# Moving the corrections and the addition of softplus from VectorE to GpSimd in a state-space scan

### What is the reference?

```python
dt = jax.nn.softplus(jnp.einsum('blr,dr->bld', dt, dt_proj_w) + dt_proj_b)
A = -jnp.exp(A_log)
deltaA = jnp.exp(dt[..., None] * A)
deltaBx = dt[..., None] * Bm[:, :, None, :] * x[..., None]

def step(h, xs):
    dA, dBx, C = xs
    h = dA * h + dBx
    y = jnp.einsum('bdn,bn->bd', h, C)
    return (h, y)
```

### What does the change do?

For nine half batches GpSimd makes the two corrections and the addition; VectorE keeps the product with x. Each of them has a step (the number in `POOL_SOFTPLUS`): GpSimd waits for the logarithm and for all scans before that step, and VectorE's product with x stands behind the scans of that step. For the first halves that is q = 3, as before; for the second halves it is q = 5, where it was q = 6. ScalarE makes 1+e and then takes 1 from it, which is one operation more. ScalarE's wait for the product with x is now one for the addition, and for the product of four half batches earlier. GpSimd does this work between two gathers of its list.

```diff
+POOL_SOFTPLUS = {(1, 0): 3, (1, 1): 5, (2, 0): 11, (2, 1): 13, (3, 0): 19, (3, 1): 21, (6, 1): 45, (7, 0): 51, (7, 1): 53}
+AFTER_X = {6: [(1, 0)], 8: [(1, 1)], 15: [(2, 0)], 17: [(2, 1)], 23: [(3, 0), (3, 1)]}
+AFTER_R = {4: [(6, 1)], 10: [(7, 0)], 12: [(7, 1)]}
...
                 if n:
-                    act.wait_ge(u_ready, n)
+                    act.wait_ge(dt_done, n)
+                if b >= 2:
+                    act.wait_ge(u_ready, n - 3)
...
-                nc.scalar.activation(lost[:, :], logs[:, 0, :], ACT.Identity, bias=1.0).then_inc(sum_ready, 1)
+                if (b, h) in POOL_SOFTPLUS:
+                    link(nc.scalar.activation(lost[:, :], logs[:, 0, :], ACT.Identity, bias=1.0))
+                    nc.scalar.activation(lost[:, :], lost[:, :], ACT.Identity, bias=less[:, 0:1]).then_inc(sum_ready, 1)
+                else:
+                    nc.scalar.activation(lost[:, :], logs[:, 0, :], ACT.Identity, bias=1.0).then_inc(sum_ready, 1)
...
+            def times_x(b, h):
+                dve.wait_ge(dt_done, 2 * b + h + 1)
+                nc.vector.tensor_tensor(u[:, b % 2, h, :], dt[:, b % 2, h, :], xT[:, h, b * L:(b + 1) * L],
+                                        ALU.mult).then_inc(u_ready, 1)
...
-                    if q in (3, 6):
-                        softplus(b + 1, (q - 3) // 3)
+                    for h in range(HALF):
+                        if (b + 1, h) in POOL_SOFTPLUS:
+                            if i == POOL_SOFTPLUS[b + 1, h]:
+                                times_x(b + 1, h)
+                        elif q == 3 + 3 * h:
+                            softplus(b + 1, h)
...
+            link = Chain(pool, pool_chain)
+
+            def softplus(b, h):
+                n = 2 * b + h
+                pool.wait_ge(ln_ready, n + 1)
+                pool.wait_ge(scanned, 2 * POOL_SOFTPLUS[b, h])
+                link(nc.gpsimd.tensor_tensor(lost[:, :], lost[:, :], logs[:, 0, :], ALU.subtract))
+                link(nc.gpsimd.tensor_tensor(lost[:, :], logs[:, 1, :], lost[:, :], ALU.subtract))
+                nc.gpsimd.tensor_tensor(dt[:, b % 2, h, :], dt[:, b % 2, h, :], lost[:, :], ALU.add).then_inc(dt_done, 1)
...
             gather_x(e + self.AHEAD)
+            for b, h in AFTER_X.get(e + self.AHEAD, ()):
+                softplus(b, h)
```

More of the change, by code:

```diff
@@ L335, in scan_stage @@
         lost = spare.sb("lost", [P, L])
+        less = spare.sb("less", [P, 1])
         logs = s.sb("logs", [P, 2, L])
@@ L370, in scan_stage @@
         yT_ready = s.sem("yT_ready")
+        pool_chain = s.sem("pool_chain")
         beside.scanned, beside.u_ready = scanned, u_ready
@@ L596, in vector_steps @@
             nc.vector.tensor_scalar(negA[:, :, :], negA[:, :, :], -1.0, None, ALU.mult).then_inc(neg_A, 1)
+            nc.vector.memset(less[:, :], -1.0)
             nc.vector.memset(dA[:, :, :, 0:1], 0.0).then_inc(cleared, 1)
@@ L621, in softplus @@
                 nc.vector.tensor_tensor(dt[:, b % 2, h, :], dt[:, b % 2, h, :], lost[:, :], ALU.add).then_inc(dt_done, 1)
-                dve.wait_ge(dt_done, n + 1)
-                nc.vector.tensor_tensor(u[:, b % 2, h, :], dt[:, b % 2, h, :], xT[:, h, b * L:(b + 1) * L],
-                                        ALU.mult).then_inc(u_ready, 1)
+                times_x(b, h)
             def gate(b):
@@ L699, in _ @@
         def _(pool):
-            for _ in beside.pool(pool):
+            link = Chain(pool, pool_chain)
[6 more added lines that the diff above has]
+                nc.gpsimd.tensor_tensor(dt[:, b % 2, h, :], dt[:, b % 2, h, :], lost[:, :], ALU.add).then_inc(dt_done, 1)
+            for _ in beside.pool(pool, softplus):
                 pass
@@ L1224, in sync, with pool @@
             sp.wait_ge(self.stored2[i], 16 * (E0 // 2))
-    def pool(self, pool):
+    def pool(self, pool, softplus):
         nc, r = self.nc, self.r
@@ L1300, in pool @@
             gather_r(e + self.AHEAD)
+            for b, h in AFTER_R.get(e + self.AHEAD, ()):
+                softplus(b, h)
             yield
```

### What does the profiler show before the change?

How to read it: one execution, slowest core, us unless ns; L and a number is a source line. 1 busy time by engine, 2 the same in 40 slices (tenths; PEclk the granted TensorE clock), 3 DMA queues, 4 the chain that set the end, 5 groups by cost and what they waited for, 6 DMA issues and landing times. The chain is left out here.

```text
span 1535.1 us, 21878 instructions
## 1 busy us (share of the span) xinstructions
PE 1315.2 (86%) x7552; PEld 903.8 (59%) x7560; DVE 1235.4 (80%) x2263; ACT 849.8 (55%) x2090; POOL 665.2 (43%) x600
## 2 busy tenths in 40 slices
PE   6968797879889757999985793689999999999997
PEld 5534344434434336888875562556767677777676
DVE  6668999989988999999985568668887555577767
ACT  5357667566788864656542565743554444443452
POOL 0027566314788746636526562059400221246200
PEclk9988999989978968999996897899999999999999
DMA  6003455453334314545535110300020233113101
GB/s 220 1 26 111 132 141 150 128 147 107 92 118 143 115 42 124 147 131 149 145 82 178 38 30 2 112 1 1 1 56 4 60 108 90 31 32 48 20 15 42
DMA packets 75891, 127.31 MB, mean 83 GB/s; under 512 B 11758, under 2 KB 38606, under 8 KB 75174
## 3 DMA queue, kind: packets, MB, share of 16 engines
q1 hardware_dynamic: 56326, 75.04, 16.3%
q0 software_dynamic: 19456, 50.88, 12.7%
HBM read 85.51 MB, written 40.37 MB: 82 GB/s over the span
## 5 line engine op out<-in xcount | busy, mean ns | idle before, releaser
L672 DVE TENSOR_TENSOR_SCAN sc_st<-sc_dA,sc_st 128x1024 f32<-128x1024 f32 x128 | 286.4, 2278 | 0.0
L2109 DVE COPY at_pT<-at_p_t 128x512 f32<-128x512 f32 (+1 forms) x192 | 109.4, 599 | 132.4 <-PE at_p_t L2002 132.3
L2060 ACT ACTIVATE at_pr<-at_p_s,at_nmx 128x512 f32<-128x512 f32 (+3 forms) x256 | 131.5, 527 | 131.0 <-DVE at_nmx L2086 130.9
L1235 POOL DMA_INDIRECT g_state<-xn_scratch,moe_tab x96 | 126.9, 1322 | 167.0 <-POOLq L99 102.0
L444 ACT ACTIVATE sc_dA<-sc_dt,g_state 128x511 f32<-128x511 f32 x256 | 168.9, 709 | 7.3 <-DVE sc_st L672 5.3
L1981 PE MATMUL at_p_s<-att_xaT,at_qT 128*128 128x512 f32 (+3 forms) x512 | 171.9, 458 | 0.0
L2015 PEld LDWEIGHTS at_p_o<-at_V,at_pT 128*128 128x128 f32 x1280 | 152.3, 192 | 29.6 <-issue 28.8
L650 DVE TENSOR_TENSOR sc_st<-sc_st,sc_p_bc 128x1024 f32<-128x1024 f32 x128 | 155.1, 1212 | 14.7 <-PE sc_p_bc L501 14.6
L640 DVE TENSOR_TENSOR sc_st<-sc_u,sc_p_bc 128x1024 f32<-128x1024 f32 x128 | 154.5, 1208 | 8.3 <-PE sc_p_y L532 8.0
L1275 POOL DMA_INDIRECT g_state<-r_scratch,moe_tab x96 | 121.4, 1264 | 85.6 <-PE e_bank L1374 58.7
L2015 PE MATMUL at_p_o<-at_V,at_pT 128*128 128x128 f32 x1280 | 153.7, 275 | 1.8 <-DVE g_state L2099 1.8
(11 more groups left out here) (294 smaller groups left out, 2643.5 us busy)
## 6 DMA issues: line engine op xcount, KB each, us to landing
y_scratch<-g_state SPq DMA_DIRECT2D x24, 768.0 KB, 5.2
g_state<-W SPq DMA_DIRECT2D x48, 256.0 KB, 5.4
r_scratch<-g_state SPq DMA_DIRECT2D x16, 512.0 KB, 4.1
y_scratch<-g_state SPq DMA_DIRECT2D x24, 192.0 KB, 2.9
xn_scratch<-g_state SPq DMA_DIRECT2D x16, 256.0 KB, 4.7
g_state<-x SPq DMA_DIRECT2D x4, 512.0 KB, 6.8
g_state<-xn_scratch SPq DMA_DIRECT2D x8, 256.0 KB, 6.6
g_state<-x SPq DMA_DIRECT2D x1, 2048.0 KB, 11.5
```

The source lines that it names most:

```text
L672: nc.vector.tensor_tensor_scan(st[:, m % RS, :, :].rearrange("p a b -> p (a b)"), dA[:, m % 4, :, :].rearrange("p a b -> p (a b)"), st[:, ...
L1235: nc.gpsimd.indirect_dma_start(out=self.xg[:, e % 4, h, :], out_offset=None, in_=self.xn_rows, in_offset=bass.IndirectOffsetOnAxis(ap=r.ta ...
L2060: ins = nc.scalar.activation(pr[:, n % 2, bank, c:c + K], p_s[:, bank, c:c + K], ACT.Exp, bias=nmx[:, n % 2, i:i + 1], accum_out=sums[:, n ...
L2109: v.tensor_copy(pT[:, n % 2, part, 0:cols], p_t[:, PT_BANK[part], 0:cols]).then_inc(pT_ready, 1)
```

### How long did it take before?

| | |
|---|---|
| median time, 3 runs | 1531.38 us (1530.76 to 1531.54) |
| the profiled execution's own time, and its span | 1536.95 us, 1535.1 us |
| VectorE busy over the span | 1235.4 us (80%) |
| TensorE busy over the span | 1315.2 us (86%) |
| ScalarE busy over the span | 849.8 us (55%) |
| GpSimd busy over the span | 665.2 us (43%) |
| the 128 scans on VectorE | 286.4 us, mean 2278 ns |
| the 256 products that read PSUM on VectorE | 155.1 us and 154.5 us, mean 1212 and 1208 ns |

### What was predicted before the run?

The prediction took VectorE to bound the scan stage. Nine half batches losing 0.7 us each, about 6 us, less 1 to 2 us from TensorE's idle time, gave 1531.4 + 4.5 = 1536 us, range 1515 to 1544 us.

### Faster or slower?

Change in run time: +0.81%.

| | median | ratio to the kernel before, with its 95% interval |
|---|---|---|
| before | 1531.46 us (1530.76 to 1534.15, 4 runs) | |
| changed | 1544.3 us (1542.91 to 1546.22, 4 runs) | 1.0081 (1.0064 to 1.0099) |

The change makes the kernel 0.81% slower, about 12.4 us. The profiled execution of the kernel before took 1536.95 us, some 5 us above its median, so the two spans, 1535.1 and 1544.4 us, show less than the timed runs do. It was timed the same (ratio 0.9999), and its span is 1532.2 us.

A forecast was written before the change was run, and what follows sets the result against it.

The forecast's parts named there:

- VectorE sets the pace: Scan stage: VectorE is busy 92.4 of 95 us late in it, so work removed or waits added there move the end.
- About 19 us taken from VectorE: Nine half batches: two corrections and an addition leave VectorE, 2.1 us each with gaps, 19 us in all.
- The logarithm comes too late for GpSimd's work to fit beside the products: Before the scans: GpSimd needs 3.7 us, but only about 0.9 us on average remains after the logarithm.
- GpSimd is shut out by the scans: VectorE's product with x waits 2.8 us behind the scans against 2.1 us saved: 0.7 us lost per half batch, about 6 us.
- ScalarE's added operation counted only as making the logarithm later: Ahead of the scans: ScalarE's extra operation, about 0.6 us, delays the logarithm; no separate cost was counted.
- 1 to 2 us given back by idle time in TensorE's waits: Idle time in TensorE's waits may take back 1 to 2 us of the roughly 6 us lost.
- Nothing for GpSimd's later gathers: GpSimd's gathers come later but run two experts ahead, so they were counted at nothing.
- The rival: GpSimd's tensor operations run at full speed beside the scans, nothing waits: about 1513 us; chance of over 0.2% faster 0.32.

### Why the time rose, and where the prediction was right and wrong

The main cause: for nine half batches GpSimd's three operations lie over VectorE's two scans, because the logarithm that they need ends at most 1.1 us before those scans start (in three of the nine 0.7 to 0.8 us after), and over the scans the two engines don't run side by side but in turns. The scans' total rose from 286.4 to 299.3 us, and VectorE waited 13.9 us more for GpSimd's addition; together 26.8 us, against about 19 us of work taken from VectorE. With GpSimd's operations and the product with x both one step later, where GpSimd runs beside the products that read PSUM, the kernel took 1520.5 us instead of 1544.3 us, with scans of 287.5 us in total and no wait for GpSimd. With the product alone one step later, and GpSimd's operations still over the scans, it took 1539.1 us, with scans of 301.1 us. A second, smaller cause is an operation added to ScalarE for each of the nine: by itself it costs about 4 us.

The balance by two windows, from the first scan of the stage to the start of its last step, in the kernel with only ScalarE's waits changed and in the changed kernel (columns: us, busy of PE, PEld, DVE, ACT, POOL, granted TensorE clock, DMA share, GB/s):

```profile
123.28:787.88 664.60, 568.85 (x3069) 368.46 (x3070) 642.37 (x521) 446.12 (x932) 394.12 (x273) 0.91 0.44 126
```

```profile
122.67:799.19 676.52, 572.75 (x3069) 372.19 (x3070) 637.21 (x494) 452.56 (x941) 474.14 (x300) 0.91 0.44 124
```

The stretch is 11.9 us longer. VectorE is busy 5.2 us less: 27 operations fewer, longer scans. It is idle 39.3 - 22.2 = 17.1 us more, of which 13.9 us are the wait for GpSimd and about 3 us more waiting for TensorE. The granted clock is the same, 0.91. The timed runs differ by 12.4 us. The 3 us are no more than two executions can differ by: against the trace of the kernel before, whose stretch is 667.40 us long (9.1 us shorter than the changed kernel's), VectorE's waits for TensorE grew by 0.6 us only (23.2 us after 22.6 us).

Point by point:

- **VectorE sets the pace, so what it loses or waits moves the end: right.** In the stretch above it is busy 94% of the time in the changed kernel, and its longer scans and waits come out at the end of the stage.
- **About 19 us taken from VectorE: right.** Nine times 0.67 + 0.69 + 0.69 us and the gaps. With GpSimd's work one step later and the collision gone, the kernel gained 12 us: ScalarE's added operation takes back about 4 us of the 19, and a longer wait for GpSimd's gathers 4.3 us.
- **The logarithm comes too late for GpSimd's work to fit beside the products: right, and it comes later than forecast.** At step 3 it ends at 152.30 us and the scans start at 152.63 us. Over the nine the room ahead of the scans is 0.5 us on average (0.3, 1.1, 0.3, 1.1, 0.3, 0, 0, 1.1 and 0 us), where the prediction had 0.9 us.
- **GpSimd is shut out by the scans, 0.7 us lost for each half batch (2.8 us of waiting less 2.1 us saved), 6 us in all: near in size, one-sided in its mechanism.** Measured, longer scans and waits make 26.8 / 9 = 3.0 us for each, and the loss is (12.9 + 13.9 - 19) / 9 = 0.9 us, 8 us in all. I had all of it as a wait behind the scans. In fact the shutting out goes both ways: half of it is scans held up by GpSimd. The kernel in which GpSimd worked on a buffer of its own and VectorE waited for nothing of it shows this: its scans were 10 us longer than those before, and it took 1547.2 us, against 1536.5 us without these operations. The Trainium skill, SBUF — State Buffer, section "Who interferes with whom", says that a VectorE instruction with two inputs in SBUF contends with a GpSimd instruction that reads SBUF, and that the one issued first keeps the shared ports for the whole instruction. The trace agrees: GpSimd's operation takes 1.27 us when no scan is ahead of it and 3.13 us when one is, the pair of scans 4.46 us alone and 6.38 us with an operation ahead of each of its parts.
- **ScalarE's added operation counted only as making the logarithm later: wrong, and this is the step that failed most.** By itself, with all else as before, it costs 0.29% (1537.1 us against 1533.3 us), about 4 us, which the sum had at nothing. By which wait it reaches the end stays open.
- **1 to 2 us given back by idle time in TensorE's waits: wrong.** VectorE's waits for TensorE did not shrink; they were 23.2 us, against 22.6 us in the trace of the kernel before and 19.3 us in that with only ScalarE's waits changed.
- **Nothing for GpSimd's later gathers: it held here only because VectorE was late itself.** The first gathers of the next phase start at 346.8 us, behind the last softplus of the first phase, and TensorE waits 10.8 us for them where it waited 6.1 us. VectorE waits 5.5 us for TensorE there, as before (5.7 us), but it had stood 2.4 us for GpSimd's addition, at 346.68 us, just ahead of that. Where it doesn't stand for the addition, the gathers hold it up instead: 8.0 us at this place with the product with x alone one step later, and 10.0 us with GpSimd's work one step later too.
- **The rival, GpSimd's operations at full speed beside the scans, about 1513 us: refuted,** as a mechanism and as a time.

So 6 us of contention were predicted, about 8 measured, and some 4 us came from the added operation, where the forecast took off 1 to 2 us; 12.4 us stands against the 4.5 us of the forecast. The direction and the main mechanism were right, the size was not: the range ended at 1544 us, and the median of 1544.3 us is just past that (1543.8 us by the ratio, just within it).

Open is how ScalarE's added operation comes to cost 4 us: the traces of two kernels that were timed the same, the one before and that with only ScalarE's waits changed, already differ by 2.9 us in span, and no place in them can be laid to it.

### What carries over to other kernels?

Moving work to an idle engine pays only if the work lies where the two don't exclude each other: look for when its input is ready, not only for which window its wait names. A wait that opens a window says nothing on whether the work closes before the window does; here input that came 3.3 to 5.2 us after the opening turned a gain of 12 us into a loss of 12 us. What stands behind the moved work in the idle engine's list moves too: late gathers cost 4.3 us even where the collision was gone. And an operation added to an engine with 45% idle time is not free by that alone: here it cost about 4 us.

### What did the runs show of the hardware?

- VectorE's scan of 128x1024 (two inputs in SBUF) and GpSimd's operation of 128x512 (two inputs in SBUF) took turns in all nine half batches: 1.27 us against 3.13 us, and 4.46 us against 6.38 us for the pair of scans. Beside VectorE's products with one input in PSUM neither slowed: 1.28 us and 1.22 us.
- GpSimd did not lose each time to a queue of VectorE work: between two scans that stood ready one behind the other, its waiting operation came in each of the nine times (the pairs took 5.5 to 6.4 us instead of 4.46 us). Its gathers were less lucky: in the kernel before one that began at 132.72 us took 5.31 us, over both scans of that step (132.84 to 137.30 us), where one beside products takes 0.92 us.
